# Last attention layer: exponentials divided by their sums on GpSimd, ahead of the transposes

**Profile.** The page is one execution under the profiler, slowest core; times in us unless marked ns, Lnnn a source line. Parts: engine busy times, 40 slices in busy tenths (PEclk is TensorE's granted clock), DMA queues, the critical chain, the costliest instruction groups (busy, mean ns, idle before and its releaser), DMA issues.

```text
span 469.7 us, 6638 instructions
## 1 busy us (share of the span) xinstructions
PE 408.8 (87%) x2309; PEld 236.3 (50%) x2310; DVE 272.7 (58%) x670; ACT 256.1 (55%) x444; POOL 37.5 (8%) x28
## 2 busy tenths in 40 slices
PE   6898889878889998798989898887879999999984
PEld 2466555654454555344555445544435555555452
DVE  5435555557768677425755657664336667467641
ACT  2215355655656667564657567457446365566641
POOL 9932003200000000000000000000000000000000
PEclk9989889999999999999999999999989999999998
DMA  8603410161321050015000100000000000000000
GB/s 308 282 1 91 125 52 2 37 147 46 61 33 45 17 78 1 0 47 92 1 0 1 45 1 1 2 0 1 0 1 0 2 1 1 0 12 2 1 1 11
DMA packets 8896, 18.23 MB, mean 39 GB/s; under 512 B 1552, under 2 KB 6672, under 8 KB 8208
## 3 DMA queue, kind: packets, MB, share of 16 engines
q1 hardware_dynamic: 8864, 17.81, 14.6%
HBM read 11.12 MB, written 2.36 MB: 29 GB/s over the span
## 4 chain that ended last, share of the span: by engine, by line
PE 69%; DVE 14%; ACT 8%; issue 6%; DMA 2%; SPq 1%; DVEq 0%; ACTq 0%
PE ps_o L833 8%; PE ps_r L718 6%; PE ps_r L715 6%; PE ps_t L888 6%; PE ps_o L905 5%; PE ps_t L752 5%; DVE row_max L944 4%; PE ps_t L806 3%; PE ps_t L801 3%; PE ps_g L866 3%; PE ps_t L729 2%; PE ps_g L849 2%; PE ps_t L774 2%; PE ps_t L786 2%; PE ps_g L874 2%
## 5 line engine op out<-in xcount | busy, mean ns | idle before, releaser
L944 DVE TENSOR_REDUCE row_max<-ps_r 128x1 f32<-128x512 f32 x132 | 88.1, 686 | 28.8 <-PE ps_r L718 23.4
L718 PE MATMUL ps_r<-k_tiles,q_tiles 128*128 128x512 f32 (+1 forms) x192 | 85.3, 459 | 18.5 <-DVE row_max L944 8.1
L1119 ACT ACTIVATE probs<-ps_t 128x1024 f32<-128x1024 f32 x66 | 67.2, 1018 | 39.8 <-PE ps_t L752 30.9
L1219 ACT ACTIVATE probs<-biased,neg_max 128x512 f32<-128x512 f32 x64 | 46.2, 722 | 42.5 <-DVE neg_max L958 42.3
L718 PEld LDWEIGHTS ps_r<-k_tiles,q_tiles 128*128 128x128 f32 x192 | 35.9, 188 | 53.0 <-DVE row_max L944 25.8
L752 PE MATMUL ps_t<-q_tiles,k_tiles 128*128 128x512 f32 x160 | 54.6, 422 | 0.2 <-ACT probs L1119 0.2
L958 DVE CUSTOM_DVE_ANT_0 biased<-ps_r,neg_mask 128x512 f32<-128x512 f32 x64 | 42.2, 686 | 19.1 <-PE ps_r L715 18.3
L888 PEld LDWEIGHTS ps_t<-w_sb,probs 128*128 128x128 f32 x256 | 28.0, 140 | 22.3 <-issue 12.1
L888 PE MATMUL ps_t<-w_sb,probs 128*128 128x128 f32 x256 | 34.2, 277 | 3.8 <-ACT probs L1219 3.3
L948 DVE CUSTOM_DVE_ANT_0 biased<-ps_r,dist_b 128x256 bf16<-128x256 f32 x64 | 25.6, 422 | 19.2 <-PE ps_r L718 16.9
L752 PEld LDWEIGHTS ps_t<-q_tiles,k_tiles 128*128 128x128 f32 x160 | 29.7, 189 | 10.9 <-issue 2.9
(11 more groups left out here) (153 smaller groups left out, 600.3 us busy)
## 6 DMA issues: line engine op xcount, KB each, us to landing
w_sb<-rest_w SPq DMA_DIRECT2D x1, 4224.0 KB, 16.8
k_tiles<-k_dram_x SPq DMA_DIRECT2D x16, 128.0 KB, 5.3
q_tiles<-hidden SPq DMA_DIRECT2D x32, 64.0 KB, 2.0
k_tiles<-k_dram SPq DMA_DIRECT2D x16, 128.0 KB, 4.8
q_tiles<-hidden SPq DMA_DIRECT2D x8, 128.0 KB, 3.3
k_tiles<-ctx_n SPq DMA_DIRECT2D x4, 256.0 KB, 3.9
w_sb<-early_w SPq DMA_DIRECT2D x1, 832.0 KB, 6.6
ctx_sb<-ctx_t SPq DMA_DIRECT2D x1, 512.0 KB, 4.7
```

What stands on the lines that cost most here:

```text
L718: pe.matmul(to[:, 0:s.keys], q_tiles[:, s.b, r.hp, g.g, r.j, q], k_tiles[:, s.b, r.hp, g.g, 0:s.keys], start=True, stop=True).then_inc(row ...
L944: dve.tensor_reduce(to, src[:, 0:SK], AX.X, ALU.max, negate=True).then_inc(row_free, 1)
L1119: ins = act.activation(to.rearrange("p c j q -> p (c j q)"), flat, ACT.Exp)
L1219: act.activation(probs3[:, u.n % 3, :], biased3[:, u.n % 2, :], ACT.Exp, bias=neg_max3[:, u.n % 16:u.n % 16 + 1], scale=-1.0, accum_out=ro ...
```

**Timings so far.**

- median of 3 runs: 471.23 us (470.8 to 471.64)
- profiled execution: 471.7 us, span 469.7 us
- TensorE matmul busy (PE): 408.8 us, 87%
- VectorE (DVE), ScalarE (ACT), GpSimd (POOL) busy: 272.7 us, 256.1 us, 37.5 us
- shares of the chain that ended last: PE 69%, DVE 14%, ACT 8%, issue 6%
- last layer's exponentials (L1219): first start 312.2 us, last 451.7 us
- TensorE busy from 400 to 420 us, and from 420 to 440 us: 19.10 and 19.88 of 20 us
- normalisation of value products (L1020, DVE, 128x256): 16 times, mean 424 ns

**Computes.**

```python
qh = (q @ Wq + bq).reshape(B, Lq, H, D)
kh = (k @ Wk + bk).reshape(B, Lk, H, D)
vh = (v @ Wv + bv).reshape(B, Lk, H, D)
attn = jnp.einsum('bqhd,bkhd->bhqk', qh, kh) / temperature
attn = jnp.where(mask[:, None, :, :], -jnp.inf, attn)
attn = jax.nn.softmax(attn, axis=-1)
out = jnp.einsum('bhqk,bkhd->bqhd', attn, vh).reshape(B, Lq, H * D)
out = out @ Wfc + bfc
out = out + q
mean = jnp.mean(out, axis=-1, keepdims=True)
var = jnp.var(out, axis=-1, keepdims=True)
out = (out - mean) * jax.lax.rsqrt(var + LN_EPS) * gamma + beta
```

**Patch.** Before, the unscaled exponentials went through the transposes and the value products, and the products were normalised at the end: VectorE made one over the sums and spread it, TensorE transposed it beside the products, ScalarE copied it out and VectorE multiplied. Now VectorE makes one over the sums of two rows once both exponentials are there, GpSimd multiplies each row's exponentials in place, the transposes wait for GpSimd, and VectorE only copies the products out of PSUM. The lag of the transposes grows from 2 to 3 ticks and the ring of exponentials from 3 to 6 rows.

```diff
-TURN_LAG, TURNED_RING, PROBS_RING = 2, 8, 3
+TURN_LAG, TURNED_RING, PROBS_RING = 3, 8, 6
...
-        first_at = cur - 1
-        before = [VALUES3[i - 2][1]] if i >= 2 else []
-        rec = at(Step("DVE", "recips", i, after=before, b=s.b), max(first_at + 3, max(PV_AT) + 1))
         begin = at(Step("PE", "values3", i, 0, after=last, b=s.b), PROBS3[-1].tick + 2)
-        val = at(Step("PE", "values3", i, 1, after=[rec, begin], b=s.b), PROBS3[-1].tick + 4)
-        back = [VALUES3[i - 2][2]] if i >= 2 else []
-        turn = at(Step("ACT", "recip_turned", i, after=[val] + back, b=s.b), 0)
-        norm3 = at(Step("DVE", "normalise3", i, after=[turn], b=s.b), 0)
-        norm3.tick = turn.tick = val.tick + 1
-        VALUES3[i] = (rec, val, norm3)
-        last = [norm3]
+        val = at(Step("PE", "values3", i, 1, after=[begin], b=s.b), PROBS3[-1].tick + 4)
+        out3 = at(Step("DVE", "attention3", i, after=[val], b=s.b), val.tick + 1)
+        VALUES3[i] = (begin, val, out3)
+        last = [out3]
...
             def turned_probs(item):
 
                 n0 = item.args[0].n
-                pe.wait_ge(exp3_done, n0 + 2)
+                pe.wait_ge(scaled3, n0 + 2)
...
-                for qt in range(2 * part):
-                    mm = pe.transpose(o[:, SQ + qt * P:SQ + (qt + 1) * P], recip_wide[:, i % 2, qt, :], w("ident"))
                 return mm
...
+            def reciprocals(n):
+
+                dve.wait_ge(exp3_done, n + 2)
+                if n >= 16:
+                    dve.wait_ge(scaled3, n - 14)
+                dve.reciprocal(recip3[:, n % 16:n % 16 + 2], row_sum3[:, n % 16:n % 16 + 2]).then_inc(recips3, 1)
+
...
-                elif name == "normalise3":
-                    ins = dve.tensor_tensor(attn3[:, args[0] % PAIRS, :], ps_o[:, 0, 0:SQ], recip_turned[:, args[0] % 2, :],
-                                            ALU.mult)
+                elif name == "attention3":
+                    ins = dve.tensor_copy(attn3[:, args[0] % PAIRS, :], ps_o[:, 0, 0:SQ])
...
             for t in range(FIRST_TICK, LAST_TICK + 1):
                 for s in steps_at("DVE", t):
                     step(s)
+                if t - 1 in UNIT_AT and UNIT_AT[t - 1].n % 2:
+                    reciprocals(UNIT_AT[t - 1].n - 1)
                 if t in ROW_AT:
                     r = ROW_AT[t]
                     row(r)
...
-                elif name == "recip_turned":
-                    ins = act.copy(recip_turned[:, args[0] % 2, :], ps_o[:, 0, SQ:2 * SQ])
...
+            def over_sum(u):
+
+                pool.wait_ge(recips3, u.n // 2 + 1)
+                pool.tensor_scalar(probs3(u.n), probs3(u.n), recip3[:, u.n % 16:u.n % 16 + 1], None,
+                                   ALU.mult).then_inc(scaled3, 1)
...
             for t in range(FIRST_TICK, LAST_TICK + 1):
                 for s in steps_at("Pool", t):
                     step(s)
+                if t in UNIT_AT:
+                    over_sum(UNIT_AT[t])
```

More of the change, by code:

```diff
@@ L305, in last_layer @@
             PROBS3.append(item)
-        first_at = cur - 1
-        before = [VALUES3[i - 2][1]] if i >= 2 else []
-        rec = at(Step("DVE", "recips", i, after=before, b=s.b), max(first_at + 3, max(PV_AT) + 1))
         begin = at(Step("PE", "values3", i, 0, after=last, b=s.b), PROBS3[-1].tick + 2)
-        val = at(Step("PE", "values3", i, 1, after=[rec, begin], b=s.b), PROBS3[-1].tick + 4)
-        back = [VALUES3[i - 2][2]] if i >= 2 else []
-        turn = at(Step("ACT", "recip_turned", i, after=[val] + back, b=s.b), 0)
-        norm3 = at(Step("DVE", "normalise3", i, after=[turn], b=s.b), 0)
-        norm3.tick = turn.tick = val.tick + 1
-        VALUES3[i] = (rec, val, norm3)
-        last = [norm3]
+        val = at(Step("PE", "values3", i, 1, after=[begin], b=s.b), PROBS3[-1].tick + 4)
+        out3 = at(Step("DVE", "attention3", i, after=[val], b=s.b), val.tick + 1)
+        VALUES3[i] = (begin, val, out3)
+        last = [out3]
         if p == PAIRS - 2:
-            FC0[s.b] = at(Step("PE", "fc", 0, after=[norm3] + last_glue, b=s.b), norm3.tick + 1)
+            FC0[s.b] = at(Step("PE", "fc", 0, after=[out3] + last_glue, b=s.b), out3.tick + 1)
             last_glue[:] = [FC0[s.b]]
-    return cur, norm3
+    return cur, out3
 _cur = 1
@@ L507, in program @@
             [("k_tiles", [P, B, 2, SG, SK], F32R)])
-        (k_high, k_low), (biased3, probs3) = in_turn(
-            [("k_high", [P, NC], F32R), ("k_low", [P, NC], F32R)], [("biased3", [P, 2, SK]), ("probs3", [P, PROBS_RING, SK])])
-        (q_tiles,), (q3_0, turned_a, recip_wide, recip_turned, spare, q3_1) = in_turn(
+        (k_high, k_low), (biased3, probs3_a) = in_turn(
+            [("k_high", [P, NC], F32R), ("k_low", [P, NC], F32R)], [("biased3", [P, 2, SK]), ("probs3_a", [P, PROBS_RING // 2, SK])])
+        (q_tiles,), (q3_0, turned_a, probs3_b, spare, q3_1) = in_turn(
             [("q_tiles", [P, B, 2, SG, 2, SQ], F32R)],
             [("q3_0", [P, PAIRS, SQ]), ("turned_a", [P, TURNED_RING // 2, SK]),
-             ("recip_wide", [P, 2, 2, P]), ("recip_turned", [P, 2, SQ]), ("spare", [P, 2 * SK]), ("q3_1", [P, PAIRS, SQ])])
+             ("probs3_b", [P, PROBS_RING // 2, SK]), ("spare", [P, SK]), ("q3_1", [P, PAIRS, SQ])])
         (mask_u8,), (hidden,) = in_turn([("mask_u8", [P, B * 2, SK], U8)], [("hidden", [P, CH * SQ])])
         neg_max3, row_sum3 = sb("neg_max3", [P, 16]), sb("row_sum3", [P, 16])
-        recip_small = sb("recip_small", [P, 2, 4])
+        recip3 = sb("recip3", [P, 16])
         scratch = sb("scratch", [P, 2, 2 * SQ])
@@ L548, in v_head, with probs3 @@
             return vals[layer][:, at:at + 32]
+        def probs3(n):
+            return (probs3_a, probs3_b)[n % 2][:, n // 2 % (PROBS_RING // 2), :]
         def turned3(n):
@@ L575, in program @@
         copied3 = sem("last_layer_copies_by_vector")
-        recips_made = sem("reciprocals_made")
+        scaled3 = sem("last_layer_exponentials_over_sums")
+        recips3 = sem("last_layer_reciprocals")
         q_zeroed, k_zeroed = sem("query_tiles_zeroed"), sem("key_tiles_set")
@@ L888, in turned_probs @@
                         mm = pe.transpose(ps_t[:, 2 * (item.m % T_SLOTS) + n - n0, c * P:(c + 1) * P],
-                                          probs3[:, n % PROBS_RING, c * P:(c + 1) * P], w("ident"))
+                                          probs3(n)[:, c * P:(c + 1) * P], w("ident"))
                 mm.then_inc(turn_full, 1)
@@ L1217, in exponentials @@
                 if u.n >= 16:
-                    act.wait_ge(done["DVE"], VALUES3[(u.n - 16) // 4][0].n + 1)
-                act.activation(probs3[:, u.n % 3, :], biased3[:, u.n % 2, :], ACT.Exp, bias=neg_max3[:, u.n % 16:u.n % 16 + 1],
+                    act.wait_ge(recips3, (u.n - 16) // 2 + 1)
+                act.activation(probs3(u.n), biased3[:, u.n % 2, :], ACT.Exp, bias=neg_max3[:, u.n % 16:u.n % 16 + 1],
                                scale=-1.0, accum_out=row_sum3[:, u.n % 16:u.n % 16 + 1]).then_inc(exp3_done, 1)
```

**Effect.** Slower: a run takes 3.4% more time than it did.

The changed kernel took 486.86 us (median of 4 runs, 485.75 to 490.92) against 471.44 us before. The ratio is 1.0336, with a 95% interval of 1.0269 to 1.0403: 15 us slower.

The account below looks back on a forecast made before the run. The prediction took TensorE to bound the second half of the last layer. From 471.2 us it added 10 for the second batch, 4 for the first and about zero at the end: 485 us, range 476 to 494.

Parts of the forecast that it names:

- The main cause: Second half of last layer: at lag 3 VectorE copies before the second maximum; TensorE idles 0.4 and 1.2 us per pair.
- The size per pair: Pair of heads in the last layer: 0.4 + 1.2 - 0.37 = +1.2 us; second batch +10, first an estimated +4.
- removed transposes: TensorE, last layer: the turned reciprocals go, 0.37 us every second time, at most 16 x 0.37 = 5.9 us saved.
- The end: End of the last layer: two ScalarE copies gained, a reciprocal and two GpSimd products lost, about zero.
- GpSimd's product: GpSimd, last layer: 64 products of 128x512, about 0.6 us each, 1.2 per two rows, fitting inside a 3.1 us period.
- the sum: Whole kernel: 471.2 + 14 = 485 us, from +10 second batch, +4 first batch, about zero at the end.
- The other side: Last layer: slack absorbs VectorE's new order, leaving the removed transposes, 471.2 - 5.9 = 465.3 us; chance of faster 0.08.

**Why the prediction was right, and where a term was not.**

The forecast was 485 us, slower by 14, and 486.86 was measured.

**The main cause is the lag, through VectorE's order, and the runs show it.** The forecast said: at a lag of 3 the transposes fall between the two maxima of a pair of rows, VectorE copies them before it takes the second maximum, and TensorE's next rows wait for it. In the trace after, TensorE idles 0.38 us ahead of the rows in one half pair and 1.13 in the other, each time released by that maximum. The changed kernel with VectorE's order alone put back, the second maximum ahead of the copies, took 473.37 us, level with the kernel before (ratio 0.9994, 0.9955 to 1.0032), and its last layer 160.45 us in the profile, against 176.90 with the change as it is and 160.21 before; the changed kernel with a lag of 4 in place of 3 and nothing else changed took 467.55 us; and the old kernel with a lag of 3 alone, and no GpSimd work in the last layer, 493.85 us. One reading of the forecast is slightly off: in the trace before, the second maximum ends at 427.44 us and not at 427.36, still 1.0 us ahead of the next rows.

**The size per pair was right.** The forecast had 0.4 and 1.2 us of new idle time less 0.37 us of removed transposes, 1.2 us a pair; the pair went from 6.56 to 7.84 us, 1.28. For the second batch's eight pairs it gave +10 us, and +8.70 was measured from the first to the last rows, which is seven and a half pairs; for the first, where other work on TensorE hides a part, an estimated +4, and +3.56 was measured.

**The end was wrong.** The forecast called it about zero: two ScalarE copies gained, a reciprocal and two GpSimd products lost. Between the last rows and the last transposes 4.45 us were lost (4.19 to 8.64), and four profiles take this loss apart. With products of 1.56 us this part took 8.64 us at a lag of 3 and 7.43 at a lag of 4; with a second operator added, which brings a product to 0.695 us, it took 6.90 and 5.69. So the length of the products costs 1.74 us at either lag, and the lag of 3 in place of 4 costs 1.21 at either length. The remaining 1.50 us (5.69 against 4.19) is what the change adds here even then, among it a reciprocal and two short products. With VectorE's order alone put back at a lag of 3 the part took 8.17 us, so 0.47 of the 1.21 comes from that order; where the rest comes from is not shown.

Behind the last transposes the gain did not show either, 17.04 us against 17.06. In the trace after, TensorE's granted clock was 0.58 of full speed from 467 to 471 us, after 2.2 us of idleness; with a lag of 4 it was 1.00 at the same place and that part took 15.54. So 1.5 us were gained and lost again. The profile shows the lower clock right behind the wait, in the one execution of the changed kernel that was profiled; no run shows that the wait brought it. With the short products at a lag of 4 the two parts of the end take 21.14 us together against 21.25 before: the forecast's zero came true there, but not in the kernel that it was made for.

**GpSimd's product was mis-sized.** The forecast took 0.6 us for a product of 128x512, half of an older 128x1024 product at 1.22 us; it measured 1.56. The older one has two operators and the new one a single one: with a second operator added the same product took 0.695 us. The error reached the sum almost only through the end, since at a lag of 3 a pair of 7.84 us has room for 4 x 1.56 = 6.25 us of products. Products of 0.695 us left the pair at 7.84 us and gave back 0.5 us in the two batches together.

**The total was closer than its terms.** By the parts of the two traces the last layer lost 16.7 us where the sum had 14: an end of +4.4 in place of zero, against +1.7 too much in the two batches. In the execution profiled after, the earlier layers, which the change doesn't touch, ended 2.6 us sooner than before; over all eight profiles, with the same code there, the last layer starts between 306.90 and 312.39 us. So it is partly luck that the forecast came within 2 us of the total.

**The other side did not come at this lag.** The forecast's counter-case was that slack would absorb the order and leave the removed transposes, 465.3 us. At a lag of 4 that is about what happens: 467.55 us, and 464.51 with the shorter product as well, where the kernel before beside them took 472.61 and 473.45 (medians). A pair takes 6.19 to 6.34 us there against 6.56 before, which fits the 0.37 us of removed transposes. No run raised the lag of the old kernel to 4, so what a lag of 4 gives by itself is not shown. In the changed kernel the number 3 undid the gain.

**What to carry to other kernels.**

When engines run a fixed order, a lag counted in ticks is more than a latency: in a program like this one, whose rows come in twos, its parity decides what an instruction stands in front of. Here an odd lag of 3 or an even one of 4 made 19 us, more than the at most 5.9 us of transposes that the change removes. For each instruction that moves, ask which engine takes it next to what, and follow the one wait that lets the bounding engine go on: here the second maximum. Where a duration comes from an older row, look that it has the same form, operators included.

**What the runs showed of the hardware.**

- GpSimd's product of 128x512 f32 by a column took 1563 ns with one operator and 695 ns with a second (times 1.0) added. At 128x128 with one operator it took 606 ns, so a column more costs (1563 - 606) / 384 = 2.5 ns with one operator; with two, (1217 - 695) / 512 = 1.0 ns by the older 128x1024 row, whose second operator adds a column. The Trainium skill (GPSIMD Engine Reference, section 3.1 on elementwise cycle accounting) gives 769 ns for 512 elements, measured with its best loop. The two-operator form is under that and the one-operator form at twice that, so here the measurement decides. Why one operator is slower stays open.
- VectorE's masked maximum did not slow down beside a busy GpSimd: it (L958, after L953) averaged 687 ns from 400 to 440 us before, with GpSimd idle, and 686 from 415 to 460 us after, with GpSimd at work.
- After 2.2 us without work, at the end of the last layer, TensorE's granted clock was 0.58 over the next 4 us, a mix of its two levels of 1.2 and 2.4 GHz: the last eight transposes took 1.76 us (466.76 to 468.52) in place of 1.07 at a lag of 4 (449.96 to 451.03), where the clock was 1.00. This is one execution.
